# Shared and routed experts: products in plain fp32 in place of three fp16 products each, with the weights loaded straight to their places

### Which function is being tuned?

```python
def _L0_ffn_ref(x, Wg, W1, b1, W2, b2, Ws1, bs1, Ws2, bs2):
    D_MODEL, D_FF, N_EXPERTS, TOP_K = (256, 1024, 8, 2)
    ...
    logits = xf @ Wg
    top_vals, top_idx = jax.lax.top_k(logits, TOP_K)
    top_w = jax.nn.softmax(top_vals, axis=-1)
    combine = jnp.zeros((T, N_EXPERTS), x.dtype).at[jnp.arange(T)[:, None], top_idx].add(top_w)
    h = jax.nn.relu(jnp.einsum('td,edf->tef', xf, W1) + b1)
    sparse = jnp.einsum('te,tef,efd->td', combine, h, W2)
    sparse = sparse + combine @ b2
    shared = jax.nn.relu(xf @ Ws1 + bs1) @ Ws2 + bs2
    out = sparse + shared
...
x = x + _L0_xattn_ref(_layernorm(x, axis=-1), ctx_1024, ...)
x = x + _L0_ffn_ref(_layernorm(x, axis=-1), ...)
x = x + _L1_xattn_ref(_layernorm(x, axis=-1), ctx_1024, ctx_1024, ...)
x = x + _L1_ffn_ref(_layernorm(x, axis=-1), ...)
```

### Which lines change?

The expert weights, the rows and the hidden layer are fp32. Each product is one fp32 matmul, so a tile has 16 matmuls up and 16 down. The two fp16 halves of a tile's rows are added into fp32 (x32), by GpSimd for the first four tiles and by VectorE for the others. The weight pieces are loaded straight into W_all: 30 of the 36 from within attention 0, six at the start of the experts stage; scaling and splitting fall away. The up weights of a routed tile are copied by VectorE to one of two fixed places ahead of the tile. The first transposed loads are issued from within the last steps of attention 0. The scatter has four buffers of 2 tiles in place of two of 4 and takes its indices without a copy, as does the gather in attention 1. The early loads of attention 1 (load_early) are issued when the scatter is done instead of at the end of the stage. The zero rows of xs are stored as contiguous 3 KB per partition instead of three broadcast rows.

```diff
--- before.py
+++ after.py
@@ -32,9 +32,12 @@
 ROWS = NTILE * SLOT
 ZEROS, ZK = (ROWS - T) // NT, 3
 PIECES = 4 * NE
-FIRST_PIECES = (0, 1, 2 * NE, 2 * NE + 1)
-REST = (2, 2 * NE + 2)
+SHARED_PIECES = (0, 1, 2 * NE, 2 * NE + 1)
 EARLY = 32
+FREE = tuple(range(2 * NE + 2, EARLY)) + tuple(range(12, 16))
+BESIDE = 10
+LATE = (16, 17) + tuple(range(EARLY, PIECES))
+assert len(SHARED_PIECES) + len(FREE) + BESIDE + len(LATE) == PIECES
 AHEAD = 4
 assert 2 * EXPERTS == SHARED
 INTER = 704
...
@@ -604,6 +605,8 @@
             if first:
                 assert ZEROS * NT == ROWS - T and ZEROS // ZK * ZK == ZEROS
                 sp.wait_ge(env["made"], 4)
+                for k in SHARED_PIECES:
+                    sp.dma_start(W_all[:, k, :], d["w"][k * P:(k + 1) * P, :]).then_inc(env["ld_shared"], 16)
             else:
                 sp.dma_start(bo_row[:, :], d["bo"]).then_inc(ld_bo, 16)
...
-            def load_piece(i, par):
-                if not isinstance(i, int) or i >= len(FIRST_PIECES):
-                    return
-                if past(i, 2):
-                    sp.wait_ge(w_lo, i - 1)
-                sp.dma_start(stage[:, par, :], d["w"][FIRST_PIECES[i] * P:(FIRST_PIECES[i] + 1) * P, :]
-                             ).then_inc(ld_w[par], 16)
-
             def clear(i, par):
 
-                sp.dma_start(d["xs"][bass.ds(i * ZEROS + T, ZEROS), :].rearrange("(j p) c -> p j c", j=ZK),
-                             zero16[0:ZEROS // ZK, :].unsqueeze(1).to_broadcast([ZEROS // ZK, ZK, 2 * D])
-                             ).then_inc(st_zero, 16)
+                sp.dma_start(d["xs"][bass.ds(i * ZEROS + T, ZEROS), :].rearrange("(p j) c -> p (j c)", j=ZK),
+                             zeros[0:ZEROS // ZK, 0:ZK * 2 * D]).then_inc(st_zero, 16)
+
+            def load_free(i, par):
+                if isinstance(i, int) and 4 <= i < FIRST:
+                    for k in FREE[2 * (i - 4):2 * (i - 4) + 2]:
+                        sp.dma_start(W_all[:, k, :], d["w"][k * P:(k + 1) * P, :]).then_inc(env["ld_routed"], 16)
+
+            def load_beside(i, par):
+                if not isinstance(i, int) and par == 0:
+                    sp.dma_start(W_all[:, 2:12, :].rearrange("p k c -> p (k c)")[:, bass.ds(i * 512 - FIRST * 512, 1024)],
+                                 d["w"][bass.ds(i * (P // 2) + (2 * P - FIRST * P // 2), P), :]).then_inc(env["ld_routed"], 16)
 
             def store_x(i, par):
                 sp.wait_ge(out_done, i * OUTK + 1)
@@ -648,13 +652,20 @@
                 sp.dma_start(d["xs"][bass.ds(i * P, P), :], xs[:, par, :, :].rearrange("p h c -> p (h c)")).then_inc(st_s[par], 16)
 
             if first:
-                skewed(sp, NT, FIRST, [(0, load), (5, load_res), (0, load_piece), (0, clear), (7, store_x), (8, store_n)])
+
+                def load_turned(i, par):
+                    if isinstance(i, int) and NT - AHEAD <= i:
+                        k = i - (NT - AHEAD)
+                        if k == 0:
+                            for h in range(2):
+                                sp.wait_ge(st_s[h], AHEAD * 16)
+                        sp.dma_start_transpose(env["eT"][:, k, :].rearrange("p (c t) -> p c t", t=SLOT),
+                                               d["xs"][k * SLOT:(k + 1) * SLOT, :]).then_inc(env["ld_eT"][k], 16)
+                skewed(sp, NT, FIRST, [(0, load), (5, load_res), (0, load_free), (0, clear), (7, store_x), (0, load_beside),
+                                       (8, store_n), (4, load_turned)])
                 for k in range(2):
                     sp.wait_ge(st_x[k], NT * 8)
                     sp.wait_ge(st_s[k], NT * 8)
-                for k in range(AHEAD):
-                    sp.dma_start_transpose(env["eT"][:, k, :].rearrange("p (c t) -> p c t", t=SLOT),
-                                           d["xs"][k * SLOT:(k + 1) * SLOT, :]).then_inc(env["ld_eT"][k], 16)
                 sp.wait_ge(st_zero, NT * 16)
             else:
                 skewed(sp, NT, FIRST, [(0, load)])
...
-            def weight_scale(i, par):
-                if isinstance(i, int) and i < len(FIRST_PIECES):
-                    act.wait_ge(ld_w[par], turns(i, par))
-                    nc.scalar.activation(stage[:, par, :], stage[:, par, :], ACT.Copy, scale=XS).then_inc(w_hi, 1)
-
-            def weight_high(i, par):
-                if isinstance(i, int) and i < len(FIRST_PIECES):
-                    act.wait_ge(w_hi, i * 2 + 1)
-                    nc.scalar.activation(W_all[:, FIRST_PIECES[i], 0, :], stage[:, par, :], ACT.Copy).then_inc(w_hi, 1)
-
             stages = [(A + 5, p_high), (A + 2, x_high), (A + 3, exps)]
             if first:
-                stages = [(5, p_high), (2, x_high), (3, exps), (9, copy_n), (7, n_high), (0, weight_scale), (0, weight_high)]
+                stages = [(5, p_high), (2, x_high), (3, exps), (9, copy_n), (7, n_high)]
...
                 v = t[:, par, :].rearrange("p (h k) -> p h k", k=KEYS)
                 nc.gpsimd.tensor_tensor(v, v, rtotal[:, par, :].unsqueeze(2).to_broadcast([P, H, KEYS]),
                                         ALU.mult).then_inc(prob_done, 1)
-
-            def weight_low(i, par):
-                if isinstance(i, int) and i < len(FIRST_PIECES):
-                    pool.wait_ge(w_hi, (i + 1) * 2)
-                    nc.gpsimd.tensor_tensor(W_all[:, FIRST_PIECES[i], 1, :], stage[:, par, :],
-                                            W_all[:, FIRST_PIECES[i], 0, :], ALU.subtract).then_inc(w_lo, 1)
 
...
                     nc.gpsimd.indirect_dma_start(
                         out=y_exp[:, par, k, :], out_offset=None, in_=d["y"][:, :],
-                        in_offset=bass.IndirectOffsetOnAxis(ap=idx[:, par, k:k + 1], axis=0)).then_inc(ld_e[par], 16)
+                        in_offset=bass.IndirectOffsetOnAxis(ap=pos[:, i, k:k + 1], axis=0)).then_inc(ld_e[par], 16)
 
             def add_shared(i, par):
                 pool.wait_ge(ld_x[par], turns(i, par))
...
+        rows = sb("rows", [P, NB * SG, 2 * D], F16)
         xT, ld_x = env["eT"], env["ld_eT"]
-        h32 = sb("h32", [P, 2, 2 * SLOT])
-        h16 = sb("h16", [P, 2, 2, FC * SLOT], F16)
+        x32 = sb("x32", [P, 2, DC * SLOT])
+        h = sb("h", [P, 2, FC * SLOT])
         y_out = sb("y_out", [P, 2, 2, D])
         table = sb("table", [1, NTILE], I32)
-        idx = sb("idx", [P, 2, 2 * SG], I32)
-
-
-        room = W_all[:, EARLY:PIECES, :, :].rearrange("p n h c -> p (n h c)")
...
         routed = [False]
 
-        def with_shared(i):
-
-            return i < SHARED if isinstance(i, int) else not routed[0]
+        def wait_joined(eng, i):
+
+            if isinstance(i, int) and i < AHEAD:
+                eng.wait_ge(joined_early, i + 1)
+            else:
+                eng.wait_ge(joined, i - (AHEAD - 1))
+
+        def join(engine, eng, i, four):
+
+            par = four % 2
+            eng.wait_ge(ld_x[four], (i - four) * 4 + 16)
+            if past(i, 2):
+                eng.wait_ge(h_ready, (i - 1) * NU)
+            return engine.tensor_tensor(x32[:, par, :], xT[:, four, 0:DC * SLOT], xT[:, four, DC * SLOT:2 * DC * SLOT], ALU.add)
 
         def expert(eng, i):
 
...
             def load(i, four):
                 if isinstance(i, int) and i < AHEAD:
                     return
-                if past(i, 4):
-                    sp.wait_ge(h_ready, (i - 3) * NU)
+                wait_joined(sp, i - AHEAD)
                 sp.dma_start_transpose(xT[:, four, :].rearrange("p (c t) -> p c t", t=SLOT),
                                        d["xs"][bass.ds(i * SLOT, SLOT), :]).then_inc(ld_x[four], 16)
 
...
                 if not isinstance(t, int) or t >= LAG:
                     store(t - LAG, (four - LAG) % 4)
 
-            def load_pieces(t):
-                for k in range(2):
-                    if past(t, 1):
-                        sp.wait_ge(w_lo[k], t)
-                    sp.dma_start(stage[:, k, :], d["w"][bass.ds((REST[k] + t) * P, P), :]).then_inc(ld_w[k], 16)
-
-            def with_pieces(t, four):
-                both(t, four)
-                if past(t, 1):
-                    load_pieces(t - 1)
+            for k in LATE:
+                sp.dma_start(W_all[:, k, :], d["w"][k * P:(k + 1) * P, :]).then_inc(env["ld_routed"], 16)
             for t in range(FIRST):
-                with_pieces(t, t % 4)
-            four_steps(sp, FIRST, SHARED, with_pieces)
-            load_pieces(SHARED - 1)
-            for k in range(2):
-                sp.wait_ge(scattered[k], NT * 16)
+                both(t, t % 4)
+            four_steps(sp, FIRST, SHARED, both)
+            for k in range(NB):
+                sp.wait_ge(scattered[k], 2 * NT * 16 // NB)
+            load_early(sp, 1, d, *early_inputs(env["stage"]), env["kv_loaded1"])
             four_steps(sp, SHARED, NTILE, both)
             for t in range(NTILE, NTILE + LAG):
                 both(t, t % 4)
 
-            for k in range(2):
```

(217 more changed lines are left out.)

26 lines of the change are left out of this document (9 added, 17 removed).

### What did one profiled run look like?

The page is one execution under the profiler, slowest core; times in us unless marked ns, Lnnn a source line. Parts: engine busy times, 40 slices in busy tenths (PEclk is TensorE's granted clock), DMA queues, the critical chain, the costliest instruction groups (busy, mean ns, idle before and its releaser), DMA issues. The chain is left out here.

```text
span 1212.2 us, 30486 instructions
## 1 busy us (share of the span) xinstructions
PE 1052.9 (87%) x9435; PEld 880.0 (73%) x9441; DVE 809.1 (67%) x1924; ACT 566.5 (47%) x1265; POOL 451.6 (37%) x586
## 2 busy tenths in 40 slices
PE   5678888599999799999999999996399988895957
PEld 4556666478888688888888888885299877782324
DVE  3699999387767555544445555542888889864958
ACT  1756777167666433333333333330165444434974
POOL 1467777306656200000000000002788766513657
PEclk8889999799999899999999999997599999997979
DMA  4245554448988422222111222206322622100003
GB/s 156 80 134 173 171 169 134 150 113 243 240 225 252 137 54 52 52 52 52 48 45 45 52 52 52 52 28 203 92 83 84 158 73 74 50 1 1 1 1 139
DMA packets 141087, 120.34 MB, mean 99 GB/s; under 512 B 72896, under 2 KB 129344, under 8 KB 140880
## 3 DMA queue, kind: packets, MB, share of 16 engines
q1 hardware_dynamic: 132816, 95.66, 28.5%
q0 software_dynamic: 7472, 22.20, 5.9%
q10 hardware_dynamic: 720, 1.47, 0.3%
HBM read 57.03 MB, written 46.73 MB: 86 GB/s over the span
## 5 line engine op out<-in xcount | busy, mean ns | idle before, releaser
L1845 ACT ACTIVATE e_h<-e_psH,e_b 128x256 f32<-128x256 f32 x440 | 182.5, 470 | 324.3 <-PE e_psH L1802 225.1
L1802 PE MATMUL e_psH<-eT,W_all 128*128 128x256 f16 x2640 | 303.3, 276 | 18.5 <-issue 7.9
L1802 PEld LDWEIGHTS e_psH<-eT,W_all 128*128 (+1 forms) x2640 | 260.7, 99 | 52.4 <-issue 17.5
L1818 PE MATMUL e_psY<-W_all,e_h 128*128 (+1 forms) x2640 | 297.0, 273 | 0.0
L1818 PEld LDWEIGHTS e_psY<-W_all,e_h 128*128 128x128 f16 x2640 | 257.9, 98 | 30.3
L1369 POOL MEMSET a_top<- 128x256 f32 x1 | 0.3, 311 | 429.7 <-POOLq L1604 429.7
L1953 DVE TENSOR_TENSOR e_h<-e_h 128x512 f16<-128x512 f32 x220 | 152.9, 695 | 7.6
L1951 DVE CAST e_h<-e_h 128x512 f16<-128x512 f32 x220 | 95.3, 433 | 76.9 <-ACT e_h L1845 74.1
L1962 DVE SCALAR_TENSOR_TENSOR e_y_out<-e_psY,e_b 128x256 f32<-128x256 f32 x110 | 41.5, 419 | 131.1 <-PE e_psY L1818 130.7
L1779 POOL DMA_INDIRECT xs_dram<-e_rows,e_idx x64 | 71.7, 1121 | 27.3 <-issue 17.1
L1361 ACT ACTIVATE a_pT<-a_psE 128x1024 f32<-128x1024 f32 x32 | 32.8, 1024 | 100.2 <-PE a_psE L1261 100.2
(11 more groups left out here) (229 smaller groups left out, 1799.4 us busy)
## 6 DMA issues: line engine op xcount, KB each, us to landing
stage<-in_w SPq DMA_DIRECT2D x36, 512.0 KB, 5.3
y_dram<-e_y_out SPq DMA_DIRECT2D x55, 256.0 KB, 2.2
xs_dram<-zero SPq DMA_DIRECT2D x32, 312.0 KB
a_x_in<-in_x SPq DMA_DIRECT2D x32, 128.0 KB, 2.0
a_x_res<-in_x SPq DMA_DIRECT2D x32, 128.0 KB, 2.2
x_dram<-a_x_out SPq DMA_DIRECT2D x32, 128.0 KB, 3.1
xs_dram<-a_xs SPq DMA_DIRECT2D x32, 128.0 KB, 1.7
e_rows<-xs_dram POOLq DMA_DIRECT2D x8, 512.0 KB, 5.1
```

Of the source, the lines that this page charges most:

```text
L1802: last = nc.tensor.matmul(psH[u][:, k * SLOT:(k + 1) * SLOT], flatW[:, bass.ds(e * 4096 + ((m * 2 + wh) * 1024 + f * P), P)], xT[:, four, ...
L1818: last = nc.tensor.matmul(psY[par][:, r * D:(r + 1) * D], h16[:, par, hh, f * SLOT + r * P:f * SLOT + (r + 1) * P], flatW[:, bass.ds(e * 4 ...
L1845: nc.scalar.activation(h32[:, u % 2, k * SLOT:(k + 1) * SLOT], psH[u][:, k * SLOT:(k + 1) * SLOT], ACT.Relu, bias=b1[:, bass.ds(e * FC + 2 ...
```

### How long did it take before?

| | before |
|---|---|
| time, median of 3 (us) | 1217.4 (1216.76 to 1218.19) |
| profiled execution: its time / its span (us) | 1213.91 / 1212.2 |
| mean granted TensorE clock | 0.953 |
| TensorE matmul busy, share of the span | 1052.9 us, 87% |
| VectorE / ScalarE / GpSimd busy | 809.1 / 566.5 / 451.6 us |
| up matmuls (L1802), count and busy | 2640, 303.3 us |
| down matmuls (L1818), count and busy | 2640, 297.0 us |
| HBM read / written | 57.03 / 46.73 MB |

### Did it help?

Slower: a run takes 13.9% more time than it did.

| | before | after |
|---|---|---|
| time, median (us) | 1217.08 (1212.68 to 1218.19) | 1384.87 (1380.74 to 1389.68) |
| ratio of the times | | 1.1395, 95% interval 1.1358 to 1.1431 |
| profiled execution: time / span (us) | 1213.91 / 1212.2 | 1380.74 / 1378.9 |
| mean granted TensorE clock | 0.953 | 0.962 |
| HBM read / written (MB) | 57.03 / 46.73 | 57.03 / 46.73 |

The account below looks back on a forecast made before the run. TensorE was taken to bound the experts stage, so the pace of its matmuls counts. From 1217.4 us, 182 us for slower fp32 tiles less 12 us of small gains gave 1387 us, range 1374 to 1401.

Parts of the forecast that it names:

- a plain fp32 product costs more TensorE time than the three fp16 products it replaces: Experts stage: a tile takes 13.8 us against 10.5, so 55 tiles add 182 us.
- The work taken off the other engines: Experts stage: work taken from ScalarE and VectorE was hidden under TensorE, so no gain was counted.
- The small terms: Routed tiles' wait, stage entry and earlier attention 1 loads: 12 us won in sum.
- The hand-over to the routed tiles: First routed tiles: wait for scatter and last weights goes, minus some 2 us for a weight copy; 7 us won.
- The entry of the stage: Start of the experts stage: of 6.13 us idle, earlier transposed loads save perhaps 2 us.
- The earlier loads for the second attention: Attention 1: its earlier loads save another 3 us or so, an estimate from no row.
- Attention 0: Bound by VectorE: freeing ScalarE and GpSimd wins little, and the burst of weight loads may cost some us.

### Why the prediction came out right, and what it sized wrongly

The prediction was 1387 us; the kernel takes 1384.87 us against 1217.08.

**The main cause: a plain fp32 product costs more TensorE time than the three fp16 products it replaces.** The experts stage has 55 tiles, and from its first product on TensorE waits only 2.07 us in it. The prediction took the cost of an fp32 matmul of 256 columns from another place of the old trace, the projection of the second attention (0.43 us, as two records of TensorE in the trace), and put 13.8 us for a tile of 32 such matmuls against 10.48 us for 96 fp16 ones. The new trace has 0.432 us and 13.81 us: 55 x 3.33 is 183 us, with 182 forecast. That this is the cause was shown from both sides. The old kernel with nothing changed but its matmuls, one fp32 for each three fp16, took 1384.45 us. The new kernel with three bf16 matmuls for each fp32 one took 1229.7 us, with tiles of 10.96 us. And at 256 columns the time goes into the streaming of the columns, not into the loading of the fp32 weights: with 128 in place of 256 columns in the routed tiles, a tile took 7.15 us in place of 13.81 with as many weight loads.

The Trainium skill, "FP8 and Floating Point Precision", section "TensorE Precision Notes", says that true fp32 takes four passes through the array, each operand being taken as a high and a low part. The trace agrees: 0.432 us against 0.109 is 3.96. Four passes with the low by low one among them replace three fp16 products that left it out.

**The work taken off the other engines bought no time that these runs can measure, as forecast.** VectorE's busy time fell by 196 us and ScalarE's by 69 us, yet the whole change took 1384.87 us and the fp32 matmuls alone, with all that work left in place, 1384.45 us.

**The small terms.** The prediction gave them 12 us in sum. In the two profiled executions they come to 16 us (183 less the 166.7 by which the span grew), in the medians to 15 us, and they are made otherwise. That the sum came so near is in part luck: 6.5 us at the first tiles were not in the forecast, and of 3 us for moved loads 0.8 came.

- The hand-over to the routed tiles, forecast at 7 us: the old kernel lost 9.6 us there (398.66 to 418.73, 20.07 us against a tile of 10.48), the new one 4.0 (452.19 to 470.00, 17.81 against 13.81), so 5.6 won. The wait for the copy of a routed tile's up weights (2.07 us) was priced, but not what follows it: the next half tile took 8.67 us in place of 6.91, at a granted clock of 0.80 (461.33 to 470.00), where the tiles on both sides have 1.00. With the fp32 matmuls alone the loss was 0.8 us, so beside them the change's own copy costs more than its new scatter wins.
- The entry of the stage, forecast at 2 us: TensorE idle for 4.03 us in place of 6.13, so 2.1 won.
- The first tiles, not forecast: against its own pace of 10.48 us a tile the old kernel lost 9.45 us in its first four tiles: its first two up products took 18.17 us (232.01 to 250.18, with a wait of 2.90 us for ScalarE and a granted clock of 0.75) and a later one 7.00 us in place of 5.24. The new kernel's first three half tiles took 23.67 us in place of 20.72 (228.22 to 251.89), so it lost 2.95. That is 6.5 won, of which 5.2 come with the fp32 matmuls alone. In the old kernel:

```profile
243.28 7.07 PE L1802 MATMUL e_psH<-eT,W_all 128*128 128x256 f16 x48 [2.90 <-ACT e_h L1845]
250.18 5.40 PE L1818 MATMUL e_psY<-W_all,e_h 128*128 128x256 f16 x48
```

- The earlier loads for the second attention, forecast at 3 us without a row: from the last down product to the end of the execution it takes 383.8 us in place of 384.6, so 0.8 won. This step failed. The old kernel had two waits of TensorE here, the first of 6.08 us for a load that the change moves, the second of 1.99 us for the context tile p_ctx, which it does not move:

```profile
833.69 3.78 PE L1171 MATMUL a_psE<-stage 128*128 128x256 f32 x8 [6.08 <-DMA stage<-in_bias]
839.46 2.93 PE L1177 MATMUL a_psS<-stage,p_ctx 128*128 128x256 f32 x6 [1.99 <-DMA p_ctx<-in_ctxT]
```

In the new one p_ctx is still issued only 5.3 us after the last down product (before: 5.6), as the stage first waits for its output stores. So the first wait shrinks to 3.5 us and the second grows to 3.9. The waits of TensorE after:

```profile
PE a_psS L1171 <- DMA p_ctx<-in_ctxT: 3.9, 1, 3.9
...
PE a_psE L1165 <- PEq L1596: 3.5, 1, 3.5
```

- Attention 0, forecast with a cost of "some us" in the range: it ended 1.7 us earlier in the profiled execution of the new kernel. But in the two other profiled executions of exactly this attention 0, with the burst of weight loads (fewer columns in the routed tiles, or three bf16 matmuls for each fp32 one), it ended 6 and 7 us later than that, while two executions of the old attention 0 ended within 0.7 us of each other. The waits of VectorE between 45 and 100 us (us in total, times, longest), in the new kernel:

```profile
DVE a_stat L899 <- DMA a_x_in<-in_x: 0.9, 2, 0.7
DVE a_x_out L974 <- DMA x_dram<-a_x_out: 0.5, 2, 0.3
```

and in the kernel with three bf16 matmuls for each fp32 one:

```profile
DVE a_x_out L974 <- DMA x_dram<-a_x_out: 2.9, 2, 1.5
DVE a_stat L899 <- DMA a_x_in<-in_x: 2.4, 2, 1.6
```

The DMA share there is 0.84 to 0.85, against 0.49 in the old kernel. So what one execution shows as a gain is given back in others, and these few do not give the price of the burst. In the times, the whole change (1384.87 us) and its matmuls alone (1384.45 us) can't be told apart: beside fp32 matmuls, the moved loads, the new scatter and the early transposes are worth nothing that these runs can measure. Beside matmuls of half precision they are worth something: the new kernel with three bf16 matmuls for each fp32 one took 1229.7 us, of which 26 us are a slower pace a matmul than that of the old fp16 ones (0.114 against 0.109 us), so the rest of the change would win 10 to 14 us there, an estimate. That the time grew by 168 us and not by 183 is owed, by these runs, to the slower matmuls themselves: alone they cost 167 us, as they hide the scatter and the first routing work (8.8 and 5.2 us).

### What carries over to other kernels?

Before three half-precision products are exchanged for one fp32 product, count column passes and not instructions: on this chip one fp32 matmul streams like four fp16 ones (0.432 and 0.109 us at 256 columns), so on a stage that TensorE bounds it loses a third, however much work it takes off the other engines. The price can be read beforehand from an fp32 matmul of the same shape in the old trace, as the distance between starts, with the records of each matmul counted. Keep the parts of such a change apart: what shortens the waits of a stage (here an estimated 10 to 14 us) shows beside the half-precision matmuls and is hidden beside the fp32 ones. And loads that are moved under an earlier stage win only down to the next wait: here TensorE's first wait, until then for a moved load, went from 6.1 to 3.5 us, the next one, for a load left behind, from 2.0 to 3.9, and 0.8 us was won.

### What did the runs show of the hardware?

- An fp32 matmul stands in the trace as two matmul records and two weight loads. The loads show 190 ns each, those of fp16 98 ns, but matmul records of 128 columns, each with such an fp32 load, start 0.112 us apart: the duration of a load record is no measure of its pace. The Trainium skill, "TensorE: Matmul & The Clock Gate", section "Weight-path perf modes", says that the fast weight load isn't used for fp32 weights; the two durations agree with that.
- bf16 matmuls that read every second element took 0.115 us (up) and 0.113 us (down), where contiguous fp16 took 0.109.
- One VectorE instruction of the routing, which took 0.42 us at its second turn, took 3.33 us while GpSimd joined the halves of the first rows. Timeline of all engines, kernel after:

```profile
226.13 3.33 DVE L1867 SCALAR_TENSOR_TENSOR stage<-stage,consts_sb 128x256 f32<-128x256 f32 x1
226.32 0.58 POOL L1750 DMA_DIRECT2D e_b<-in_b  x1
226.89 2.28 POOL L1702 TENSOR_TENSOR e_x<-eT 128x512 f32<-128x512 f16 x2
...
231.78 0.42 DVE L1867 SCALAR_TENSOR_TENSOR stage<-stage,consts_sb 128x256 f32<-128x256 f32 x1
```

  The other two executions with this joining on GpSimd show the same 3.33 us beside its 2.28 us, and two executions of the old routing, without it, show 0.42 us at both turns. That the two engines got in each other's way is thus the likely reading; no run tested it alone, and TensorE did not wait for that instruction.
